# Bank pairs and order of a kernel's tail, a bias moved from TensorE to VectorE, and a start by sequence

**Profiler page.** The page is one execution under the profiler, slowest core; times in us unless marked ns, Lnnn a source line. Parts: engine busy times, 40 slices in busy tenths (PEclk is TensorE's granted clock), DMA queues, the critical chain, the costliest instruction groups (busy, mean ns, idle before and its releaser), DMA issues.

```text
span 2711.8 us, 37389 instructions; the slowest of 8 cores (2703.2 to 2711.8 us)
## 1 busy us (share of the span) xinstructions
PE 2609.6 (96%) x13153; PEld 1291.0 (48%) x13384; DVE 1223.8 (45%) x1849; ACT 596.3 (22%) x843; POOL 346.7 (13%) x755
## 2 busy tenths in 40 slices
PE   6999999997999999999999999999999999999995
PEld 5544444445444455444554445444464444644442
DVE  5315554335246444364443635346362553616523
ACT  6542210003321024200241013310133101430001
POOL 2101111111011101110111100011010110101101
PEclk9999999998999999999999999999999999999997
DMA  7986769942435542555335552354523545244430
GB/s 187 201 222 182 194 154 190 204 105 71 148 109 171 171 145 97 163 167 186 113 101 172 171 194 94 109 187 155 194 86 125 173 154 192 80 140 159 152 101 31
DMA packets 110313, 403.57 MB, mean 149 GB/s; under 512 B 12724, under 2 KB 12724, under 8 KB 108084
## 3 DMA queue, kind: packets, MB, share of 16 engines
q1 hardware_dynamic: 97316, 360.79, 40.3%
q0 software_dynamic: 12816, 40.38, 9.6%
HBM read 382.25 MB, written 58.72 MB: 163 GB/s over the span
## 4 chain that ended last, share of the span: by engine, by line
PE 88%; DVE 3%; issue 2%; DMA 2%; ACT 2%; POOL 1%; another core or an unknown queue 0%; DVEq 0%; ACTq 0%; POOLq 0%; SPq 0%
PE ps L506 16%; PE ps L493 16%; PE ps L480 15%; PE ps L519 15%; PE ps L531 8%; PE ps L391 7%; PE ps L465 6%; PE ps L440 4%; DMA wr<-s_w 2%; DVE xs L667 1%; PE ps L420 1%; ACT xs L1046 1%; PE ps L445 0%; DVE xs L670 0%; DVE h L687 0%
## 5 line engine op out<-in xcount | busy, mean ns | idle before, releaser
L480 PE MATMUL ps<-act,wr 128*128 128x512 bf16 x2001 | 449.0, 379 | 14.8 <-ACT act L1051 8.3
L519 PE MATMUL ps<-act,wr 128*128 128x512 bf16 x1735 | 394.9, 379 | 7.8 <-POOL act L1217 4.0
L506 PE MATMUL ps<-act,wr 128*128 128x512 bf16 x1506 | 346.5, 380 | 3.8 <-DMA wr<-s_w 2.2
L493 PE MATMUL ps<-act,wr 128*128 128x512 bf16 x1506 | 345.6, 379 | 1.6
L480 PEld LDWEIGHTS ps<-act,wr 128*128 128x128 bf16 x2048 | 199.3, 98 | 250.1 <-issue 17.1
L787 DVE TENSOR_TENSOR db<-ps,act 128x512 f32<-128x512 f32 x128 | 88.5, 691 | 425.3 <-PE ps L506 425.3
L519 PEld LDWEIGHTS ps<-act,wr 128*128 128x128 bf16 x1792 | 174.1, 98 | 213.6 <-issue 7.8
L465 PE MATMUL ps<-xnT,wr 128*128 128x258 bf16 x2048 | 241.2, 277 | 3.6 <-ACT xnT L999 1.3
L506 PEld LDWEIGHTS ps<-act,wr 128*128 128x128 bf16 x1536 | 150.5, 98 | 185.0 <-issue 4.9
L493 PEld LDWEIGHTS ps<-act,wr 128*128 128x128 bf16 x1536 | 150.2, 98 | 180.7
L531 PE MATMUL ps<-xnT,wr 128*128 128x512 bf16 x1024 | 232.8, 380 | 0.0
(11 more groups left out here) (106 smaller groups left out, 2231.2 us busy)
## 6 DMA issues: line engine op xcount, KB each, us to landing
wr<-s_w SPq DMA_DIRECT2D x480, 512.0 KB, 3.3
s_w<-wr SPq DMA_DIRECT2D x80, 512.0 KB, 8.8
wr<-wst POOLq DMA_DIRECT2D x64, 512.0 KB, 10.1
h<-x SPq DMA_DIRECT2D x32, 512.0 KB, 4.7
o<-h SPq DMA_DIRECT2D x32, 512.0 KB, 5.1
h<-wst SPq DMA_DIRECT2D x11, 1024.0 KB, 8.5
x<-x SPq DMA_DIRECT2D x22, 512.0 KB, 4.8
ffs<-wst SPq DMA_DIRECT2D x5, 1024.0 KB, 8.4
```

The lines of the kernel that those rows point to most:

```text
L480: i = e.matmul(bank(dt_bank(it, m)), wt(n, k), mt(ud[it], k), start=(k == 0), stop=(k == 15))
L493: i = e.matmul(bank(A_BANK[j % 3]), wt(n, k), mt(dl[it], k), start=(k == 0), stop=(k == 15))
L506: i = e.matmul(bank(B_BANK[j % 3]), wt(n, k), mt(dl[it], k), start=(k == 0), stop=(k == 15))
L519: i = e.matmul(bank(A_BANK[c_ring(it, m)]), wt(n, k), mt(xh[it], k), start=(k == 0), stop=(k == 15))
```

**Timings so far.**

- median of 3 runs: 2711.35 us (2711.31 to 3226.19)
- the profiled execution: its time, its span: 2713.34 us, 2711.8 us
- spans of the cores: 2703.2 to 2711.8 us
- granted clock, mean of each core: 0.991 to 0.993
- TensorE busy: 2609.6 us, 96%
- VectorE, ScalarE, GpSimd busy: 1223.8 us (45%), 596.3 us (22%), 346.7 us (13%)
- DMA, mean: 149 GB/s
- 15 matmuls of an ff tile: block 0's first, block 0's second: 6.13 us, 3.40 us
- start of Wo in the last block: 2631.64 us
- 2640 to 2660 us: TensorE, VectorE busy; granted clock: 17.6 us, 9.6 us; 0.91
- 2660 to 2680 us: the same: 12.8 us, 12.4 us; 0.88
- 2680 to 2712 us: the same: 13.2 us, 7.3 us; 0.66
- a tile's operations on VectorE: two halves of statistics and their aggregate: 0.69, 0.68, 0.21 us
- its `h` sum (both halves), `hnT` copy, last sum: 1.41, 0.68, 1.23 us

**Computes.**

```python
# x (16, 2048, 1024); ln = layer norm over the features without weights
xz = ln(x) @ W_in.T;  u, z = split(xz)            # 2 x 2048
u = silu(conv1d(u, 3 taps) + conv_b)
delta = softplus(u @ W_dt.T)
dA = exp(delta @ (-exp(A_proj)).T);  dBu = (delta @ B_proj.T) * u
xs[t] = dA[t] * xs[t-1] + dBu[t];    ds[t] = ds[t-1] + u[t] * xs[t]
y = (xs @ C_proj.T) * z * ds
h = x + ln(y @ W_out.T)
idx = argmax(log_softmax(logits) + gumbel(u8))
out = h + ln(ln(h) @ W[idx] + b[idx])
```

**Patch.** Four parts, each with its own buffers and waits. In the last block the Wo and ff tiles take turns on the bank pairs 0, 2 and 4 instead of 0, 2 and (for ff) 4 alone, the transposed `hn` stays on 6 and 7, and TensorE, VectorE, ScalarE and GpSimd have new orders for these tiles; the last store goes out in two halves. The two bias matmuls of each ff tile go, with the code that split the bias; VectorE adds the f32 bias while it copies the banks to `ffs`, the statistics and ScalarE's norm then read `ffs`, and the next user of the banks waits for VectorE (`v_f`) and not for ScalarE (`a_ff`). At the start, the row tiles come in the order 0, 1, the halo, 2, 3; the first three U units run first for sequence 0 and then for sequence 1, GpSimd normalizes the halo, and ScalarE's table for silu is loaded ahead. All eight gathers of the expert's matrix are issued before the norms of block 0.

```diff
 def x_ord(it, t):
-    return 4 * it + 1 + t
+    return (0, 1, 3, 4, 2)[t] if it == 0 else 4 * it + 1 + t
+def xn_done(it, t):
+    q = x_ord(it, t)
+    return q + 1 if q < 2 else q
 def xt_done(it, t):
-    return t + 2 if it == 0 else 5 * it + t + 1
+    return x_ord(0, t) + 1 if it == 0 else 5 * it + t + 1
 def wo_bank(it, g):
...
         return 6 * (g % 2)
-    return 2 if it == NIT - 1 and g % 2 == 1 else 0
+    return (0, 2, 4, 0)[g] if it == NIT - 1 else 0
 def h_bank(it, g):
...
         return 6
-    return 4 if it == NIT - 1 else 0
+    return (2, 4, 0, 2)[g] if it == NIT - 1 else 0
 U_BANK = [2, 4, 6]
...
                 b = bank16(q % 2)
-                e.wait_ge(a_x1, q + 1)
-                if t >= 2 or it == 0 and t == 1:
+                if t < 0:
+                    e.wait_ge(g_x0, 1)
+                else:
+                    e.wait_ge(a_x1, xn_done(it, t))
+                if it == 0:
+                    if q >= 2:
+                        e.wait_ge(a_xt, q - 1)
+                elif t >= 2:
                     e.wait_ge(a_xt, xt_done(it, t - 2))
...
                 elif it >= 3 and t == 0:
-                    e.wait_ge(a_ff, 8 * (it - 1))
+                    e.wait_ge(v_f, 8 * (it - 1))
                 for k in range(8):
...
                     if g == 0:
-                        e.wait_ge(a_ff, 8 * it)
+                        e.wait_ge(v_f, 8 * it)
                     if g == 1:
                         e.wait_ge(v_y, 16 * NIT)
-                    if g >= 2:
-                        e.wait_ge(v_h, 2 * (4 * it + g - 1))
+                    if g == 3:
+                        e.wait_ge(v_h, 2 * (4 * it + 1))
                 for k in range(16):
...
                     e.wait_ge(v_h, 2 * (4 * it + 4))
-                if g >= 1:
-                    e.wait_ge(a_ff, 2 * c)
+                elif it == NIT - 1 and g < 3:
+                    e.wait_ge(v_h, 2 * (4 * it + (2, 3, 4)[g]))
+                if it == NIT - 1 and g == 3:
+                    e.wait_ge(v_f, 2 * (4 * it + 1))
+                elif it < NIT - 1 and g >= 1:
+                    e.wait_ge(v_f, 2 * c)
                 if c == 0:
                     e.wait_ge(wf_in, 128)
-                    e.wait_ge(v_bias, 7)
                 for k in range(8):
                     for hf in range(2):
-                        e.matmul(bank(b + hf),
-                                 hnT[:, (g % 2) * DM + k * 128:(g % 2) * DM + (k + 1) * 128],
-                                 wf_sb[:, k * DM + hf * 512:k * DM + hf * 512 + 512],
-                                 start=(k == 0), stop=False)
-                for hf in range(2):
-                    i = e.matmul(bank(b + hf), ones128[:, :],
-                                 bias3[:, hf * 512:(hf + 1) * 512], start=False, stop=True)
+                        i = e.matmul(bank(b + hf),
+                                     hnT[:, (g % 2) * DM + k * 128:(g % 2) * DM + (k + 1) * 128],
+                                     wf_sb[:, k * DM + hf * 512:k * DM + hf * 512 + 512],
+                                     start=(k == 0), stop=(k == 7))
                 i.then_inc(pe_ff, 1)
...
                 i.then_inc(pe_u, 1)
+            def u_half(m, s):
+                xt = xnT[0][:, :].rearrange("p (k s w) -> p k s w", s=NSEQ, w=W)
+                if s == 0 and m % 2 == 0:
+                    wait_weights(e, m // 2)
+                if m == 0:
+                    e.wait_ge(a_xt, 3 + 2 * s)
+                for k in range(8):
+                    i = e.matmul(bank(u_bank(0, m) + s)[:, 0:W], wt(m // 2, (m % 2) * 8 + k),
+                                 xt[:, k, s, :], start=(k == 0), stop=(k == 7))
+                if s == 1:
+                    i.then_inc(pe_u, 1)
             def dt_unit(it, m, n):
...
                 i.then_inc(pe_z, 1)
-            e.wait_ge(v_c, 6)
-            for t in range(-1, 4):
+            e.wait_ge(v_c, 5)
+            for t in (0, 1, -1):
                 x_tile(0, t)
+            x_tile(0, 2)
+            for m in range(3):
+                u_half(m, 0)
+            x_tile(0, 3)
+            for m in range(3):
+                u_half(m, 1)
             for ph in range(NPH):
...
                 if ph == 0:
-                    for m in range(16):
+                    for m in range(3, 16):
                         if m in (6, 8, 10, 12):
...
             wo_tile(last, 1)
+            wo_tile(last, 2)
             h_tile(last, 0)
-            wo_tile(last, 2)
+            wo_tile(last, 3)
+            h_tile(last, 1)
             ff_tile(last, 0)
-            h_tile(last, 1)
-            wo_tile(last, 3)
+            h_tile(last, 2)
             ff_tile(last, 1)
-            h_tile(last, 2)
             ff_tile(last, 2)
...
             def ff_stats(it, g):
+                c = 4 * it + g
                 b = ff_bank(it, g)
-                e.wait_ge(pe_ff, 4 * it + g + 1)
-                stats(4, 4 * it + g, bank(b), bank(b + 1))
+                f = slot(ffs, g % 2, DM)
+                e.wait_ge(pe_ff, c + 1)
+                if c == 0:
+                    e.wait_ge(bias_in, 16)
+                if c >= 2:
+                    e.wait_ge(v_o, c - 1)
+                for hf in range(2):
+                    e.tensor_tensor(f[:, hf * 512:(hf + 1) * 512], bank(b + hf),
+                                    bias[:, hf * 512:(hf + 1) * 512],
+                                    op=ALU.add).then_inc(v_f, 1)
+                e.wait_ge(v_f, 2 * c + 2)
+                stats(4, c, f[:, 0:512], f[:, 512:1024])
             def o_sum(it, g):
...
-            def bias_parts():
-                e.wait_ge(bias_in, 16)
-                hi, mid = slot(hnT, 0, DM), slot(hnT, 1, DM)
-                e.tensor_copy(hi, brow[:, :]).then_inc(v_bias, 1)
-                e.wait_ge(v_bias, 1)
-                e.tensor_tensor(brow[:, :], brow[:, :], hi,
...
                     gumbel()
-                    for j in range(3):
-                        e.tensor_single_scalar(pmask[:, j:j + 1], iota2d[:, 0:1], float(j),
-                                               op=ALU.is_equal).then_inc(v_gum, 1)
-                    e.wait_ge(v_gum, 18)
-                    bias_parts()
                 elif ph == 1:
...
             h_sum(last, 1)
-            h_turned(last, 0)
             h_stats(last, 1)
             wo_stats(last, 2)
+            h_turned(last, 0)
             h_sum(last, 2)
+            h_stats(last, 2)
+            wo_stats(last, 3)
             h_turned(last, 1)
-            h_stats(last, 2)
-            ff_stats(last, 0)
-            wo_stats(last, 3)
             h_sum(last, 3)
             h_stats(last, 3)
+            h_turned(last, 2)
+            ff_stats(last, 0)
+            ff_stats(last, 1)
             o_sum(last, 0)
-            h_turned(last, 2)
-            ff_stats(last, 1)
-            o_sum(last, 1)
             h_turned(last, 3)
             ff_stats(last, 2)
+            o_sum(last, 1)
+            ff_stats(last, 3)
             o_sum(last, 2)
-            ff_stats(last, 3)
-            o_sum(last, 3)
+            for hf in range(2):
+                a = slot(h, 3, DM)[:, hf * 512:(hf + 1) * 512]
+                e.wait_ge(a_ff, 8 * last + 7 + hf)
+                e.tensor_tensor(a, a, slot(ffs, 1, DM)[:, hf * 512:(hf + 1) * 512],
+                                op=ALU.add).then_inc(v_o, 1)
         @block.scalar
...
                 c = 4 * it + g
-                b = ff_bank(it, g)
                 e.wait_ge(g_l[4], 4 * c + 4)
-                if c >= 2:
-                    e.wait_ge(v_o, c - 1)
+                f = slot(ffs, g % 2, DM)
                 for hf in range(2):
-                    e.activation(slot(ffs, g % 2, DM)[:, hf * 512:(hf + 1) * 512],
-                                 bank(b + hf), AF.Identity, bias=st(4, c, 17, 18),
+                    e.activation(f[:, hf * 512:(hf + 1) * 512], f[:, hf * 512:(hf + 1) * 512],
+                                 AF.Identity, bias=st(4, c, 17, 18),
                                  scale=st(4, c, 15, 16)).then_inc(a_ff, 1)
...
                 e.activation(t8n[:, :], t8n[:, :], AF.Ln).then_inc(a_gum, 1)
-            for t in range(-1, 4):
-                x_norm(0, t)
-                if t >= 0:
-                    x_turned(0, t - 1)
+            e.wait_ge(v_c, 2)
+            e.activation(t8n[:, :], mhalf[:, :], AF.Silu)
+            x_norm(0, 0)
+            x_norm(0, 1)
+            x_turned(0, 0)
+            x_turned(0, 1)
+            x_norm(0, 2)
+            x_turned(0, -1)
+            x_norm(0, 3)
+            x_turned(0, 2)
             x_turned(0, 3)
...
             h_norm(last, 2)
+            h_norm(last, 3)
             ff_norm(last, 0)
-            h_norm(last, 3)
             ff_norm(last, 1)
...
             e.wait_ge(v_c, 2)
-            for t in range(-1, 4):
-                norm(1, x_ord(0, t))
-                load_cast(t + 2)
+            for q in range(5):
```

(76 more changed lines are left out.)

**Effect.** Change in run time: -1.7%.

| | before | after |
|---|---|---|
| median time | 2711.57 us | 2666.73 us |
| ratio, 95% interval | | 0.9834 (0.9812 to 0.9856) |
| spans of the cores in the profiled execution | 2703.2 to 2711.8 us | 2657.9 to 2664.6 us |
| TensorE busy | 2609.6 us, 96% | 2599.1 us, 98% |
| VectorE busy | 1223.8 us | 1256.2 us |

The change takes 44.8 us, 1.7%, off the kernel; 51 us were forecast, and 2666.73 lies in the forecast range.

A forecast was written before the change was run, and what follows sets the result against it. The prediction took TensorE, busy for 96% of the span, to set the time nearly everywhere. Savings of 12 us (bias matmuls), 15 (waits), 20 (tail) and 4 (start) summed to 51 us, giving 2660 us, range 2645 to 2680.

The forecast's parts named there:

- Bias matmuls: Ff tiles: each dropped TensorE pair saves 0.43 us; 28 pairs ahead of the tail, about 12 us.
- VectorE's two additions per tile: Ff tiles: VectorE takes over the bias at an estimated 1.4 us per tile; nothing counted against, VectorE busy only 45%.
- Waits of blocks 0 and 1: Blocks 0 and 1: gather wait, half-clock matmuls and waits for ScalarE's ffs mostly vanish, 15 us taken of 18.
- Tail: Last block from Wo's start: four bank pairs end Wo near 2660, then VectorE rules; end near 2691, 20 us earlier.
- the last chain and store: End of the tail: follows some 23 us of VectorE statistics, sums and copies, with the end near 2691.
- Start: Kernel start: U can begin near 19 instead of 25.13 by sequence; 4 us taken.
- the pace of the conv taps: Start, after U begins: conv taps pace what follows, so only 4 us is taken for the earlier U.
- The other side: Middle blocks: 39 us of added VectorE work makes TensorE wait; with the tail's gain also lost, about 2720 us.

**Why the prediction was right, and where it was not.**

The main cause of the gain is that TensorE, which was busy for 96% of the time, lost waits and instructions of its own, at three places: 17.4 us in the tail of the last block (79.4 to 62.0 us), 16.5 us in blocks 0 and 1 between their Wo stages (110.5 to 94.0 us), 11.5 us in the blocks after them (1925.0 to 1913.5 us). The forecast named these three and a fourth, the start, which gave nothing. The sum came out as 44.8 us where 51 were forecast.

- **Bias matmuls, forecast 12 us for the 28 pairs ahead of the tail.** Right. 24 of them lie in the stretch that became 11.5 us shorter, 10.3 by the forecast's 0.43 us each. With one pair of matmuls of the same size put ahead of each ff tile the stretch took 10.6 us more, 0.44 us each; the four in block 0 cost 1.0 us. VectorE's two additions per tile took 1.28 us (1.4 estimated) and were not felt there. About 1 us of this stretch's gain has no cause assigned.
- **Waits of blocks 0 and 1 for ScalarE's norm of `ffs` and for the last gather, forecast 15 us, with four bias pairs 16.7.** Right, 16.5 measured. With TensorE waiting for ScalarE's norm again the stretch took 10.2 us more, since waits of 3.7 and 3.9 us came back and the work behind them ran in part at half clock. With four gathers issued late again it took 5.2 us more. With the pairs that is 16.4 us, but single changes need not add up: a wait of TensorE for VectorE's sum into `h`, 2.24 us before and 0.47 after, is assigned to none of them.
- **Tail, forecast 20 us.** The mechanism was right, the size 2.6 us too large. The first 40 us run without a gap of TensorE. The end was put at 59.4 us after the start of Wo and came at 62.0 in the mean of the cores, 62.3 on the slowest. There the last Wo tile ended after 28.2 us (28.4 in the forecast), and VectorE took 23.8 us from there to the end of its last statistics (23 in the forecast), 3.1 us of them idle. The mis-sized term is the last chain and store (what follows the last statistics), for which the sum left 8 us: it took 10.3 there. The kernel before had 9.5 us for it, and another 0.8 us came from a GpSimd operation that took 1.03 us instead of 0.23 while VectorE summed the tile before. The other part is the last ff tile. TensorE waits 3.6 us for VectorE's copy of the last transposed tile, which VectorE reaches only after two ff statistics and a sum, and on six of eight cores the tile then runs in part at half clock (5.3 us instead of 3.6 on the slowest), so that VectorE waits 1.3 us for it; on the two cores where it ran at full clock the tail took 61.0 us. The forecast gave the whole gain to the bank pairs and orders, and that was not right either: with the old banks, orders and store, but the bias on VectorE, the tail took 72.4 us. So 7.0 us of 17.4 come from VectorE freeing the ff banks and from the four dropped pairs, and 10.4 us from the banks and the orders, which were not taken apart; the store in two halves took as long from ScalarE's last norm on as the whole one, 7.5 us.
- **Start, forecast 4 us.** This step failed: the start gained nothing, and with the old one put back alone the kernel took 2664.0 us instead of 2666.4. U does begin about 5.3 us earlier in the mean of the cores (5.5 between the two slowest cores, 19.66 us against 25.13). The forecast had the pace of the conv taps take 2 us of such a lead. Two things took more. First, on the one core where VectorE never waited for block 1's rows, the lead over the old start was 5.2 us at the first matmul of U and 1.1 us at the sixth unit: the first 24 matmuls took 5.08 us and the next 24 only 2.81, at a granted clock of 1.00 over both and for a reason that no run shows, and TensorE waited 1.26 us for the rows of the second sequence and 1.02 and 0.78 us for taps. The 1.1 us stayed, and the dt stage, which follows the U stages, began 1.2 us earlier there (91.29 us against 92.44). Second, VectorE's list has the statistics of block 1's rows behind the second unit's taps, and with the lead it reaches them before their load has landed. It waited for them on seven of the eight cores, up to 5.3 us in all and 3.1 us in the mean, and not at all in the kernel before or with the old start put back. The third unit's taps stand behind that wait, and TensorE waits for these. With both, the dt stage began at 94.1 us in the mean of the cores, against 92.1 with the old start: a lead of 1.1 us less a wait of 3.1 is a loss of 2.0. With the rows put two units later, block 0's U ended 3.0 us earlier in the mean, 1.0 us ahead of the old start, before another wait took it back. The rows also land later: on core 2 the first of them came at 34.50 us, with the old start by 32.45 us at the latest; why was not tested. On such a list the Trainium skill, "Perfetto Trace Analysis", section "Tensor Engine Instruction (MATMUL, LD_WEIGHTS)", says that VectorE, ScalarE and GpSimd run their instructions strictly first in, first out; the trace agrees, as on core 2 the third unit's taps started only after the 4.47 us wait for a DMA.
- **The other side.** The added VectorE work was feared to stall the middle blocks. VectorE was busy for 1256.2 us instead of 1223.8, and on the slowest core of the changed kernel TensorE never waits for the bias addition. It does wait 4.7 us in block 0 for VectorE's copies into `hnT`, in stretches of 1.0 to 2.0 us.

**What to carry to other kernels.**

Where one engine sets the time, let a first reader that only copies the PSUM banks out free them, and let statistics and norms read the copy: that took waits off TensorE in blocks 0 and 1 and with them the half-clock work behind those waits. Before work is pulled forward, look through the lists of the helping engines for the next instruction that waits for a load; part of a lead ends there, here about 3 us. Putting the instruction back freed those 3 us and made a wait elsewhere; pulling the load forward was not tried. An instruction of the limiting engine is worth its full time only where it waits for nobody: a pair of matmuls was worth 0.44 us in the long blocks and nothing in the tail.

**What the runs showed of the hardware.**

One GpSimd operation on one column (L1186) took 0.23 us in most places and 1.03 us where VectorE added two SBUF operands at the same time, and this one lies on the chain that ends the kernel. Timeline of the changed kernel, VectorE and GpSimd:

```profile
2654.20 1.20 DVE L751 TENSOR_TENSOR h<-h,ffs 128x1024 f32<-128x1024 f32 x1
2654.45 1.03 POOL L1186 TENSOR_SCALAR sm<-sm 128x1 f32<-128x1 f32 x1 [2.93 <-DVE sm L677]
2655.63 0.57 POOL L1189 TENSOR_TENSOR sm<-sm,mhalf 128x1 f32<-128x1 f32 x1
```

VectorE's sum ends at 2655.40 and GpSimd's operation at 2655.48. The Trainium skill, "SBUF — State Buffer", section "SBUF: two separate sides", has it that a VectorE operation with two SBUF inputs holds the port pair shared with GpSimd for its whole length against a GpSimd operation that reads SBUF; the two ends, 0.08 us apart, agree with that. On core 1 the sum began just after this operation, and the next one on GpSimd took 1.31 us instead of 0.57:

```profile
2654.38 0.23 POOL L1186 TENSOR_SCALAR sm<-sm 128x1 f32<-128x1 f32 x1 [1.69 <-DVE sm L677]
2654.75 1.31 POOL L1189 TENSOR_TENSOR sm<-sm,mhalf 128x1 f32<-128x1 f32 x1
```

So the sum of the tile before costs 0.7 to 0.8 us on the last tile's norm. In the kernel before, where VectorE stood idle then, the chain from the last statistics to the end took 9.5 us instead of 10.3.

Not every wait of TensorE costs clock. After 1.0 to 1.3 us of idle time block 0's first ff tile ran at full clock on all eight cores (3.61 us for 16 matmuls); its third took 5.30 us after 1.95 us on the slowest core, and 3.61 us after 2.04 us on core 1 of the same execution. Even after 3.6 us, ahead of the last ff tile of the tail, two cores of eight ran it at full clock. So the stretch between the two Wo stages took either 93 or about 94.7 us on most cores of the changed kernel, and 92.7 to 92.9 on all of them with the old start.
